# Two graph layers over 64 graphs: the FFN's first product from rounded high and low parts, with new stage lists

## What was changed

x2T and W1 are each split into a high part, rounded to fp32r by ScalarE, and a low part, what the rounding left, by a subtraction on VectorE. W1 is split once, at the first graph, from a staging area in gT; x2T once per graph, by a new cast at the end of ScalarE's X1 and a new VectorE stage x2. F1 becomes three fp32r matmuls for each float32 one, and its first piece waits for the low part. The lists of all engines are laid out anew. In the old list ScalarE has work with Exp between all four Gelu stages F1.0 to F1.3; in the new one only between F1.1 and F1.2 and around the four. GpSimd's X1 and e0 stand at other places, and on VectorE the stages S0, H1, N0 and X1 stand elsewhere among the others.

```diff
--- before.py
+++ after.py
@@ -68,28 +68,28 @@
 
 ORDER_TEXTS = {
     "PE": """
-A0.0/1 A1.1.2/3 A1.1.3/3 Z1/3 T0.4/1 v1.0/2 T0.5/1 W1/3 T0.6/1 S1.1/2 T0.7/1 v1.1/2 A0.1/1 X1/3 o0/1 v1.2/2
-F1.0/3 v1.3/2 H1.1/2 N0/1 F1.1/3 k0/0 L0.0/1 T1.1/2 q0/0 L0.1/1 F1.2/3 R0.0/0 A1.0.0/2 A1.0.1/2 A1.0.2/2
-A1.0.3/2 v0/0 x1/1 F1.3/3 T0.0/0 k1/1 q1/1 T0.1/0 F2.0/3 S1.0/1 F2.1/3 F2.2/3 H1.0/1 F2.3/3 T0.2/0 T1.0/1
-T0.3/0 A1.1.0/2 A1.1.1/2 R0.1/0
+T0.3/1 A1.1.0/3 A1.1.1/3 R0.1/1 A1.1.2/3 A1.1.3/3 A0.0/1 Z1/3 v1.0/2 T0.4/1 S1.1/2 T0.5/1 W1/3 T0.6/1 T0.7/1
+v1.1/2 A0.1/1 H1.1/2 o0/1 X1/3 v1.2/2 T1.1/2 v1.3/2 N0/1 F1.0/3 L0.0/1 k0/0 F1.1/3 L0.1/1 q0/0 F1.2/3
+A1.0.0/2 A1.0.1/2 R0.0/0 v0/0 F1.3/3 x1/1 A1.0.2/2 A1.0.3/2 q1/1 k1/1 F2.0/3 S1.0/1 T0.0/0 F2.1/3 T0.1/0
+F2.2/3 H1.0/1 T0.2/0 F2.3/3 T1.0/1
 """,
     "DVE": """
-R0.5/1 S0.5/1 R0.6/1 W1/3 S0.6/1 R0.7/1 S0.7/1 v1.0/2 r1/3 S1.4/2 S1.5/2 X1/3 v1.1/2 S1.6/2 O0/1 v1.2/2
-S1.7/2 N0/1 H1.1/2 T1.0/2 T1.1/2 v1.3/2 T1.2/2 m0/0 T1.3/2 F0/1 V1/2 R0.0/0 S0.0/0 Y0/1 R0.1/0 R0.2/0 T1.4/2
-S0.1/0 x1/1 T1.5/2 S0.2/0 R0.3/0 T1.6/2 S1.0/1 S1.1/1 S1.2/1 S1.3/1 H1.0/1 S0.3/0 T1.7/2 r2/3 m1/1 Y1/3
-R0.4/0 S0.4/0
+N0/1 x2/3 T1.0/2 T1.1/2 T1.2/2 m0/0 T1.3/2 F0/1 v1.3/2 V1/2 Y0/1 R0.0/0 R0.1/0 S0.0/0 S0.1/0 R0.2/0 R0.3/0
+x1/1 S0.2/0 T1.4/2 S0.3/0 T1.5/2 S1.0/1 S1.1/1 S1.2/1 S1.3/1 H1.0/1 T1.6/2 T1.7/2 m1/1 r2/3 R0.4/0 R0.5/0
+S0.4/0 S0.5/0 R0.6/0 R0.7/0 S0.6/0 S0.7/0 W1/2 Y1/3 S1.4/1 S1.5/1 v1.0/1 r1/2 S1.6/1 S1.7/1 H1.1/1 X1/2
+v1.1/1 O0/0 v1.2/1
 """,
     "ACT": """
-S1.3/2 H1.0/2 S0.3/1 T0.2/1 T1.0/2 T1.1/2 T1.2/2 T1.3/2 T0.3/1 o0.0/1 S0.4/1 V1/3 S0.5/1 T0.4/1 S0.6/1
-T0.5/1 S0.7/1 T0.6/1 T0.7/1 S1.4/2 o0.1/1 S1.5/2 X1/3 S1.6/2 F1.0/3 H1.1/2 N0/1 S1.7/2 F1.1/3 k0/0 T1.4/2
-T1.5/2 T1.6/2 q0/0 T1.7/2 F1.2/3 S0.0/0 x1/1 v0/0 S0.1/0 T0.0/0 F1.3/3 k1/1 q1/1 S0.2/0 T0.1/0 S1.0/1 S1.1/1
-S1.2/1
+k1/2 S0.2/1 T0.0/1 S1.0/2 S1.1/2 T0.1/1 S1.2/2 S1.3/2 H1.0/2 S0.3/1 T0.2/1 T1.0/2 T1.1/2 T1.2/2 T1.3/2
+T0.3/1 V1/3 o0.0/1 S0.4/1 S0.5/1 T0.4/1 S0.6/1 T0.5/1 S0.7/1 T0.6/1 S1.4/2 T0.7/1 S1.5/2 S1.6/2 o0.1/1
+H1.1/2 S1.7/2 X1/3 N0/1 F1.0/3 k0/0 F1.1/3 T1.4/2 T1.5/2 T1.6/2 T1.7/2 q0/0 F1.2/3 v0/0 x1/1 F1.3/3 S0.0/0
+S0.1/0 q1/1
 """,
     "POOL": """
-X1/3 F0/1 Y0/1 r2/3 Y1/3 r1/2 O0/0 b1/1 e0/0
+F0/1 e0/1 Y0/1 r2/3 Y1/3 b1/1 r1/2 X1/2 O0/0
 """,
     "SP": """
-load_xT/0 load_adj/0 load_adjT/1 load_xTf/0 load_x/0 Y1/3
+load_xTf/1 load_adjT/1 load_x/1 load_xT/0 load_adj/0 Y1/3
 """,
 }
 ORDERS = {engine: [(name.split(".")[0], *map(int, name.split(".")[1:]), int(lag))
@@ -119,7 +119,7 @@
         wo1 = sb("wo1_sb", [P, C, D])
         wq1h, wq1l, wk1h, wk1l = (sb(f"w{a}1{b}_sb", [P, C, D], F32R) for a in "qk" for b in "hl")
         wv1h, wv1l = (sb(f"wv1{b}_sb", [P, C, R, D], F32R) for b in "hl")
-        w1 = sb("w1_sb", [P, C, FF])
+        w1h, w1l = (sb(f"w1{b}_sb", [P, C, FF], F32R) for b in "hl")
         w2 = sb("w2_sb", [P, FC, D])
 
         rep = {name: sb(f"rep_{name}", [P, 1, D]) for name in
@@ -172,6 +172,8 @@
         gT = sb("gT", [P, FC, N])
         oT1, at1 = (sb(a, [P, C, N]) for a in ("oT1", "at1"))
         x2T = at1
+        x2h, x2l = (sb(a, [P, C, N], F32R) for a in ("x2h", "x2l"))
+        w1_in = gT[:, :, :].rearrange("p (c a) n -> p c (a n)", c=C)
 
         stage = A1[:, :, :, :, :].rearrange("p r q t n -> p (r q t n)")
         wv1_in = stage[:, 0:C * R * D].rearrange("p (c r d) -> p c r d", c=C, r=R)
@@ -229,6 +231,8 @@
         rT1_psum, at1_ready = sem("rT1_psum"), sem("at1_ready")
         wo1_psum, r1_ready, n1_ready, n1g_ready = sem("wo1_psum"), sem("r1_ready"), sem("n1_ready"), sem("n1g_ready")
         x2b_ready, x2T_psum, x2T_ready = sem("x2b_ready"), sem("x2T_psum"), sem("x2T_ready")
+        x2h_ready, x2l_ready = sem("x2h_ready"), sem("x2l_ready")
+        wffh_ready, wffl_ready = sem("wffh_ready"), sem("wffl_ready")
         up_psum, gT_ready = sem("up_psum"), sem("gT_ready")
         down_psum, r2_ready, n2_ready = sem("down_psum"), sem("r2_ready"), sem("n2_ready")
         n2g_ready, out_ready = sem("n2g_ready"), sem("out_ready")
@@ -245,7 +249,7 @@
         late += [(wq1_in, chunks(w["L1_gnn_Wq"]), wq1_loaded), (wk1_in, chunks(w["L1_gnn_Wk"]), wk1_loaded)]
         late += [(wv1_in[:, :, r, :], chunks(w["L1_gnn_Wv"][r]), wv1_loaded) for r in range(R)]
         late += [(bv[:, r, 0, :], w["L1_gnn_bv"][r].partition_broadcast(P), bv_loaded) for r in range(R)]
-        late += [(wo1[:, :, :], chunks(w["L1_gnn_Wo"]), wo1_loaded), (w1[:, :, :], chunks(w["L1_gnn_W1"]), w1_loaded),
+        late += [(wo1[:, :, :], chunks(w["L1_gnn_Wo"]), wo1_loaded), (w1_in, chunks(w["L1_gnn_W1"]), w1_loaded),
                  (w2[:, :, :], chunks(w["L1_gnn_W2"]), w2_loaded)]
         REPS = 16 * (len(rep) + 1)
         narrow = [(col[name][:, :], w[name].rearrange("(c p) -> p c", p=P)) for name in col]
@@ -506,11 +510,16 @@
                 nc.scalar.copy(oT1[:, :, :], two(O1)).then_inc(oT1_ready, 1)
 
             def X1(n):
+                if not later(n):
+                    act.wait_ge(w1_loaded, 16)
+                    nc.scalar.copy(w1h[:, :, :], w1_in).then_inc(wffh_ready, 1)
                 act.wait_ge(x2T_psum, n + 1)
                 for c in range(C):
                     last = nc.scalar.activation(x2T[:, c, :], two(G0)[:, c, :], ACT.Identity,
                                                 bias=col["L1_gnn_beta1"][:, c:c + 1], scale=col["L1_gnn_g1"][:, c:c + 1])
                 last.then_inc(x2T_ready, 1)
+                act.wait_ge(x2T_ready, n + 1)
+                nc.scalar.copy(x2h[:, :, :], x2T[:, :, :]).then_inc(x2h_ready, 1)
 
             def F1(n, g):
                 act.wait_ge(up_psum, n * FB + g + 1)
@@ -687,6 +696,16 @@
             def X1(n):
                 normalise("a1", n, r1, r1, n1_ready)
 
+            def x2(n):
+                if not later(n):
+                    dve.wait_ge(wffh_ready, 1)
+                    nc.vector.tensor_tensor(w1l[:, :, :], w1_in, w1h[:, :, :].bitcast(F32), ALU.subtract)\
+                        .then_inc(wffl_ready, 1)
+                    dve.wait_ge(wffl_ready, 1)
+                dve.wait_ge(x2h_ready, n + 1)
+                nc.vector.tensor_tensor(x2l[:, :, :], x2T[:, :, :], x2h[:, :, :].bitcast(F32), ALU.subtract)\
+                    .then_inc(x2l_ready, 1)
+
             def r2_(n):
                 dve.wait_ge(down_psum, (n + 1) * 2 * T)
                 dve.wait_ge(x2b_ready, n + 1)
@@ -702,7 +721,7 @@
             all_graphs({"m0": m0, "R0": R0, "S0": S0_, "O0": O0_, "N0": N0,
                         "F0": F0,
                         "Y0": Y0, "x1": x1_, "m1": m1, "v1": v1, "S1": S1_, "H1": H1, "T1": T1_, "V1": V1_,
-                        "W1": W1, "r1": r1_, "X1": X1, "r2": r2_, "Y1": Y1}, dve.Fori, ORDERS["DVE"])
+                        "W1": W1, "r1": r1_, "X1": X1, "x2": x2, "r2": r2_, "Y1": Y1}, dve.Fori, ORDERS["DVE"])
 
         @block.tensor
         def _(pe):
@@ -846,11 +865,11 @@
                 pe.wait_ge(max0_ready, next0(n, 1))
                 flip(SC[0], x1).then_inc(xT1_psum, 1)
 
-            def split_channels(bank_, wh, wl):
+            def split_channels(bank_, wh, wl, xh, xl, at=0):
                 for o in range(2):
-                    cols = slice(P * o, P * o + P)
-                    last = split_mm(two(bank_)[:, o, :], [(wh[:, c, cols], xh1[:, c, :]) for c in range(C)],
-                                    [(wl[:, c, cols], xl1[:, c, :]) for c in range(C)])
+                    cols = slice(at + P * o, at + P * o + P)
+                    last = split_mm(two(bank_)[:, o, :], [(wh[:, c, cols], xh[:, c, :]) for c in range(C)],
+                                    [(wl[:, c, cols], xl[:, c, :]) for c in range(C)])
                 return last
 
             def q1(n):
@@ -858,14 +877,14 @@
                 if later(n):
                     pe.wait_ge(PT1_ready, n * U)
                 pe.wait_ge(max0_ready, next0(n, 2))
-                split_channels(SC[1], wq1h, wq1l).then_inc(q1_psum, 1)
+                split_channels(SC[1], wq1h, wq1l, xh1, xl1).then_inc(q1_psum, 1)
 
             def k1(n):
                 pe.wait_ge(xl1_ready, n + 1)
                 if later(n):
                     pe.wait_ge(PT1_ready, n * U)
                 pe.wait_ge(max0_ready, next0(n, 3))
-                split_channels(SC[2], wk1h, wk1l).then_inc(k1_psum, 1)
+                split_channels(SC[2], wk1h, wk1l, xh1, xl1).then_inc(k1_psum, 1)
 
             def v1(n, r):
                 if r == 0:
@@ -940,12 +959,10 @@
 
             def F1(n, g):
                 if g == 0:
-                    pe.wait_ge(x2T_ready, n + 1)
+                    pe.wait_ge(x2l_ready, n + 1)
                 else:
                     pe.wait_ge(gT_ready, n * FB + g)
-                if not later(n):
-                    pe.wait_ge(w1_loaded, 16)
-                channels(G0, w1, x2T, cols=2 * P * g).then_inc(up_psum, 1)
+                split_channels(G0, w1h, w1l, x2h, x2l, at=2 * P * g).then_inc(up_psum, 1)
 
```

## The program it belongs to

```python
# layer 1, for every graph: src is layer 0's output, 256 x 256
scores = jnp.einsum('bhid,bhjd->bhij', q, k) / np.sqrt(dh)
attn = jax.nn.softmax(scores, axis=-1)
for r in range(Wv.shape[0]):                      # 4 relations
    v_r = (src @ Wv[r] + bv[r]).reshape(Bb, Nn, h, dh).transpose(0, 2, 1, 3)
    mask = (adj_matrix == r)[:, None]
    out = out + jnp.einsum('bhij,bhjd->bhid', attn * mask, v_r)
attn_out = out.transpose(0, 2, 1, 3).reshape(Bb, Nn, Dm) @ Wo + bo
x = _ln(src + attn_out, g1, beta1)
ff = jax.nn.gelu(x @ W1 + b1, approximate=False) @ W2 + b2   # x @ W1 is the product that changes
return _ln(x + ff, g2, beta2)
```

## Baseline

| what | value |
|---|---|
| median of 3 runs | 4073.65 us (4059.08 to 4079.59) |
| the profiled execution | 4060.83 us, span 4059.3 us |
| TensorE busy | 3704.0 us, 91% of the span |
| VectorE busy | 3533.2 us, 87% |
| ScalarE busy | 2881.9 us, 71%, of it 500 table loads of 1283 ns |
| GpSimd busy | 973.6 us, 24% |
| between 1000 and 3000 us (32 steps of the loop, 62.5 us each) | TensorE busy 1857.15 us, VectorE 1776.80, ScalarE 1454.25, GpSimd 488.95; granted clock 0.99 |
| layer 1's xh on ScalarE, xl on VectorE | 0.59 and 0.69 us each |
| a GpSimd addition of 128x512 | 1.3 us, x1's (line 369) 3.12 us in the mean |

### Its profile

The page is one execution under the profiler, slowest core; times in us unless marked ns, Lnnn a source line. Parts: engine busy times, 40 slices in busy tenths (PEclk is TensorE's granted clock), DMA queues, the critical chain, the costliest instruction groups (busy, mean ns, idle before and its releaser), DMA issues. The chain is left out here.

```text
span 4059.3 us, 88315 instructions
## 1 busy us (share of the span) xinstructions
PE 3704.0 (91%) x30720; PEld 2800.8 (69%) x30720; DVE 3533.2 (87%) x7491; ACT 2881.9 (71%) x7226; POOL 973.6 (24%) x778
## 2 busy tenths in 40 slices
PE   6899999999999999999999999999999999999997
PEld 4677667677677677677776776767767767767765
DVE  4888898998998988989888889899899898998994
ACT  4677777777777777777766767777777777777773
POOL 0122222222222222222222122222222222222221
PEclk7999999999999999999999999999999999999999
DMA  3000001000000000000000000000000000000000
GB/s 99 19 27 31 21 26 31 21 26 25 26 26 21 28 28 21 28 28 21 26 29 20 28 21 26 31 21 26 24 28 26 21 28 28 21 28 28 21 21 9
DMA packets 113439, 107.93 MB, mean 27 GB/s; under 512 B 9216, under 2 KB 113152, under 8 KB 113408
## 3 DMA queue, kind: packets, MB, share of 16 engines
q1 hardware_dynamic: 110736, 107.51, 8.7%
q10 hardware_dynamic: 2672, 0.01, 0.0%
HBM read 90.71 MB, written 16.78 MB: 26 GB/s over the span
## 5 line engine op out<-in xcount | busy, mean ns | idle before, releaser
L662 DVE TENSOR_TENSOR A<-PT,M 128x2048 f32<-128x2048 f32 x512 | 1220.6, 2394 | 9.2 <-PE O L711 4.0
L427 ACT ACTIVATE P<-P 128x256 f32<-128x256 f32 x1024 | 516.2, 510 | 114.8 <-DVE P L584 113.8
L343 POOL TENSOR_TENSOR rs_b<-ve_b,minus_half 128x2 f32<-128x2 f32 x128 | 111.6, 872 | 1853.0 <-DVE ve_b L543 1853.0
L711 PE MATMUL G<-at,w_sb 128*128 128x256 f32 x2048 | 512.6, 395 | 4.6 <-ACT gT L519 3.5
L711 PE MATMUL O<-A,V 128*32 128x256 f32 x8192 | 479.9, 381 | 2.0 <-DVE A L662 2.0
L711 PE MATMUL G<-w_sb,gT 128*128 128x256 f32 x2048 | 479.7, 382 | 1.9 <-ACT gT L519 1.9
L488 ACT ACTIVATE SC<-SC,nb 128x256 f32<-128x256 f32 x1024 | 461.2, 455 | 9.4 <-DVE nb L640 8.5
L576 DVE CUSTOM_DVE_ANT_0 P<-SC,negm 128x256 f32<-128x256 f32 x1024 | 387.0, 419 | 92.9 <-issue 92.9
L584 DVE SCALAR_TENSOR_TENSOR P<-P 128x514 f32<-128x514 f32 x512 | 459.0, 897 | 9.0
L711 PEld LDWEIGHTS G<-at,w_sb 128*128 128x128 f32 x2048 | 389.9, 198 | 69.8 <-ACT at L511 15.3
L711 PEld LDWEIGHTS G<-w_sb,gT 128*128 128x128 f32 x2048 | 374.2, 190 | 66.4 <-issue 20.6
(11 more groups left out here) (120 smaller groups left out, 7641.9 us busy)
## 6 DMA issues: line engine op xcount, KB each, us to landing
xT<-in_xT SPq DMA_DIRECT2D x64, 256.0 KB, 2.9
adj_in<-in_adj SPq DMA_DIRECT2D x64, 256.0 KB, 3.1
xTf<-in_xT SPq DMA_DIRECT2D x64, 256.0 KB, 2.7
xb<-in_x SPq DMA_DIRECT2D x64, 256.0 KB, 2.7
adjT_in<-in_adjT SPq DMA_DIRECT2D x64, 256.0 KB, 3.6
out_x<-r SPq DMA_DIRECT2D x64, 256.0 KB, 2.2
w_sb<-in_L_gnn_W SPq DMA_DIRECT2D x2, 1024.0 KB, 9.6
A<-in_L_gnn_Wv SPq DMA_DIRECT2D x4, 256.0 KB, 7.4
```

The costliest lines, as they stand in the source:

```text
L343: nc.gpsimd.tensor_tensor(rs[:, :], var[:, :], minus_half[:, :], ALU.pow).then_inc(rstd_ready, 1)
L427: last = nc.scalar.activation(pb[:, 0:N], pb[:, 0:N], ACT.Exp, bias=pb[:, N:N + 1], scale=-1.0, accum_out=sum0[:, t, u:u + 1])
L662: nc.vector.tensor_tensor(A1[:, :, q, :, :], probs, M1[:, :, :, :], ALU.mult).then_inc(A1_ready, 1)
L711: return nc.tensor.matmul(out_, lhsT, rhs, start=start, stop=stop)
```

## Expected

TensorE was taken to set the pace, busy 58.0 of 62.5 us per graph; 1.4 us (F1) plus 1.5 (idle time) less 0.2 (new waits) is 2.7 us per graph, about 173 us: 4073.65 becomes 3900 us, range 3770 to 4020.

## Measured

Run time went down by 8.6%.

The kernel after took 3720.85 us (median of 4 runs, 3718.32 to 3726.16) against 4074.66 us: a ratio of 0.9139 with a 95% interval of 0.9113 to 0.9166. It is faster by 8.6%, about twice what was forecast.

A forecast was written before the change was run, and what follows sets the result against it.

The forecast's parts named there:

- the idle time: TensorE idles 2.4 us for the shift and 1.9 us for x1 per graph; about 1.5 of 4.3 us counted on.
- the two collisions: VectorE and GpSimd at once on SBUF: cast 1.23 us against 0.17 alone, x1's addition 3.14 us against 1.3.
- the slow stretches: On TensorE after idle time, eight matmuls took 3.19 instead of 1.9 us; some of these stretches counted on to go.
- The product F1: On TensorE, 32 float32 instructions, 7.1 us per graph, become 48 rounded ones, 5.7 us: 1.4 us saved, about 90 in all.
- The new waits: Some 0.2 us per graph taken off the summed savings for waits that the change adds.
- The latency of the split: Between X1 and F1.0, 0.59 us cast plus 0.69 us subtraction, 1.3 us, covered by v1.2, T1.1, v1.3 and N0.
- The third place where VectorE holds up TensorE: Slower end: VectorE, with 0.69 us more, holds up a full TensorE queue, 3 us per graph, 4150 us; slower 0.06.
- The halved table loads: On ScalarE, F1's Gelus in pairs remove half of the table loads, 5.1 us per graph.

## Looking back

### Why the prediction was wrong: the idle time that it counted on by a third went almost whole

The forecast was 3900 us, 173 us less; the time became 3720.85 us, 354 us less. The direction was right, and so were the two collisions that the forecast named. What they cost was mis-sized, and the slow stretches were misread.

The main cause is that VectorE and GpSimd no longer work in SBUF at the same moments ahead of two stages that TensorE waits for. Before, TensorE waited 2.4 us per graph for the shift and 1.9 us for x1. With only GpSimd's list replaced by the new one the first wait was gone and the kernel took 3910.80 us (ratio 0.9655); with one 2.3 us product of VectorE moved behind x1 as well, and a stage that reads PSUM moved ahead of x1, both were gone and it took 3751.13 us (ratio 0.9259), with F1 still in float32. Those two changes of order give 7.4% where the whole change gives 8.6%.

- **The idle time, forecast at 1.5 of 4.3 us per graph: this step failed.** The whole change left 0.8 us, so 3.5 went, against 1.3 with the 0.2 taken off that the forecast set aside for new waits. The forecast had read a cause for each wait in the rows, the cast of 1.23 us and the addition of 3.14 us, but booked a third, with no row behind the third. The addition took 1.9 us more than its like, the whole of its wait. The cast took 1.1 us more, under half of the 2.4 us; the rest lay just ahead of it, in a normalise of 2.31 us that the forecast left out, where one of the same size took 0.73 us in the same step. In the kernel before:

```profile
2006.62 0.73 DVE L549 TENSOR_SCALAR r<-r,mv_a,rs_a 128x256 f32<-128x256 f32 x2
...
2012.30 2.31 DVE L549 TENSOR_SCALAR h<-h,mv_a,rs_a 128x256 f32<-128x256 f32 x2
...
2014.42 1.31 POOL L385 TENSOR_TENSOR x2b<-r,rep_L_gnn_g 128x512 f32<-128x512 f32 x1
...
2016.10 0.68 PE L897 MATMUL SC<-ident,shift 128*128 128x128 f32 x2 [2.41 <-DVE shift L649]
```

  The three GpSimd additions that the forecast put beside the cast ran beside the normalise and the cast together, and only the third (2014.42) beside the cast. Where the collision went, the wait went with it, and TensorE's queue held enough other work: with both gone and F1 in float32 it was busy for 56.7 of the 57.0 us of a step.
- **The product F1, forecast at 1.4 us per graph: right, as part of the whole.** With the new lists alone the kernel took 3794.03 us, so the rounded product brought the last 73 us, 1.3 us per step. But the forecast took it for a saving of its own. Put alone into the old lists, with two stages moved to make room for it, it made the kernel no faster (ratio 1.0014): it took 1.1 us per step from TensorE's busy time, the waits for the shift, for x1 and for a copy of VectorE together grew by 0.6 us, from 4.3 to 4.9, and a clock that fell behind x1's wait in about every third step cost the other 0.5 us in the mean. Here the shorter product counted in full only once the waits for other engines were gone.
- **The slow stretches: a wrong reading.** The eight matmuls of 3.19 us, quoted as a cost of each graph, came from one of eight long steps among 63; in a common step the same matmuls took 1.89 us behind the same idle time. With 3.3 us more in each of the eight and 1.4 in a ninth, the lower clock had cost some 28 us of the run before. The 62.5 us per graph was too long by 1.1 us, mostly for the same reason: most steps took 61.4.
- **The new waits, forecast at 0.2 us: about 0.8, and included in the 3.5 us above.** TensorE now waits 0.8 us per step for ScalarE's copy of a transposed block. With the two changes of order alone it waited 0.2.
- **The latency of the split: right.** TensorE waited 4.0 us in the whole run for the low part of x2T, in 64 graphs. The 1.3 us were covered:

```profile
L730 PE MATMUL G<-x2h,w1h_sb 128*128 128x256 f32 x1024 | 329.7, 322 | 9.2 <-ACT gT L528 5.3 <-DVE x2l L706 4.0
```

- **The third place where VectorE holds up TensorE, the way to a slower end: it did not come.** Its 4150 us does not follow from its 3 us per graph, which are 192 us: on the forecast of 3900 they make 4092, and with F1's saving alone 4176. VectorE became shorter instead, from 3533.2 to 3300.1 us of busy time with the new subtraction in it, since the normalise, the cast and others no longer stretched. One of these others after:

```profile
L593 DVE SCALAR_TENSOR_TENSOR P<-P 128x514 f32<-128x514 f32 x512 | 338.2, 692 | 0.0
```

  The same row had a mean of 897 ns before.
- **The halved table loads, named but not counted:** put back into the new kernel they cost 1.3 of their 5.1 us per step, in a wait for q1T. They are no part of the gain over the old order, as the kernel with the two changes of order has all eight and a step of 57.0 us. The new order needs the halving to be worth its full 5.1 us per step.

The sum as measured: 3.5 us of idle time and 1.3 us of F1 make 4.8 of the 5.1 us by which a common step became shorter. TensorE's busy time shows the rest: it fell from 56.9 us per step to 56.7 with the new lists alone and to 55.4 with the split, and all idle time from 4.5 to 0.9. The 5.1 us times 63 steps, with the 28 us of the long steps, are about 350 us, against 354 between the medians. The rest of the new lists earned nothing that could be seen: with float32 the two changes of order alone were 43 us faster than all lists new. The split on top of these two alone was not run.

The Trainium skill says in "SBUF — State Buffer", section "Who interferes with whom", that VectorE and GpSimd contend through one shared port pair, which is an exclusive lock, and that a VectorE instruction with two SBUF inputs contends with a GpSimd instruction that reads SBUF. The trace agrees: an addition of 1.27 us on GpSimd, begun 0.27 us after a product of VectorE with two inputs in SBUF, ended 1.11 us behind that product and took 3.13 us. The Trainium skill's "FP8 and Floating Point Precision", section "TensorE Precision Notes", has float32 as four passes; here a float32 product of 256 columns took two instructions of 0.223 us, 0.446 us, and one of the three rounded ones 0.116 to 0.12 us, 3.7 to 3.8 times less, which is close to the four.

### What to carry to other kernels

Look for an instruction that takes longer in one place than its like elsewhere, and see what the other of VectorE and GpSimd does at that moment; where the busiest engine waited right behind it here, moving one of the two was worth the whole wait (steps 2.6 us shorter for a wait of 2.4, and 1.8 for one of 1.9). Add up by how much the instructions ahead of the wait took longer than their like, book the wait in full when that sum covers it, and take a saving on the busiest engine only after its waits are gone: here the same split was worth 73 us without them and nothing with them. Before a row is multiplied by the number of steps, see whether it is the same in the other steps.

### What the runs showed of the hardware

- An addition of 128x512 on GpSimd and a product on VectorE, both from SBUF, ran nearly in turn: 3.13 us in place of 1.27, ending 1.11 us behind the product. VectorE's cast of 128x8, begun 0.11 us after a GpSimd addition, ended 0.03 us behind it and took 1.23 us in place of 0.17. VectorE's normalise took 1192 ns in the mean and 405 without GpSimd beside it. A copy that the new lists put beside such an addition (the kernel's rsp1) went from 428 to 1463 ns in the mean, and the trace shows no engine that waited for it.
- After idle times of about 2 us TensorE's clock fell to 1.2 GHz for some microseconds, apart from the first two steps and the last, in nine steps of 63 in the kernel before (twice in eight of them, 3.3 us longer), in 25 of 63 with GpSimd's list alone new (1.7 us longer), in about every third step with the split alone in the old lists (1.5 us longer), and not in the other steps with the same idle times. In the kernel after, where a common step has no wait over 0.8 us, all of the 63 steps but the first two and the last took 56.3 us. What picks the steps in which it falls was not tried.
